# Graph attention, third layer: masking half of the tiles behind the exponential on GpSimd

**Profiler page.** One profiled execution on the slowest core, in us unless ns is written; L12 is line 12 of the kernel. 1 busy time (PEld: TensorE's weight loads), 2 busy tenths in 40 slices (PEclk: granted clock), 3 DMA queues, 4 the chain that ended last, 5 costly groups with the idle time before them and its releaser, 6 DMA issues.

```text
span 3642.7 us, 53154 instructions
## 1 busy us (share of the span) xinstructions
PE 2619.6 (72%) x16733; PEld 1240.9 (34%) x16837; DVE 2418.4 (66%) x6917; ACT 1664.0 (46%) x1869; POOL 793.6 (22%) x642
## 2 busy tenths in 40 slices
PE   3667965788757877569786697856967669667695
PEld 1242332423424234242333333333333333424334
DVE  4785567855677656776567765776656766578664
ACT  1453534644446444354443454544544536346352
POOL 1340024300243002330133301332014320143101
PEclk8877988889878898778897798977989779887797
DMA  2001000010000100001000010000000000000100
GB/s 70 7 1 36 1 7 6 1 36 1 7 6 1 36 1 7 6 6 31 1 7 6 11 26 1 7 6 17 20 1 7 7 21 15 1 7 1 28 9 6
DMA packets 47317, 43.19 MB, mean 12 GB/s; under 512 B 14576, under 2 KB 33648, under 8 KB 47024
## 3 DMA queue, kind: packets, MB, share of 16 engines
q1 hardware_dynamic: 47024, 39.57, 4.4%
HBM read 10.03 MB, written 4.19 MB: 4 GB/s over the span
## 4 chain that ended last, share of the span: by engine, by line
issue 55%; PE 18%; DVE 12%; POOL 10%; ACT 4%; POOLq 0%; DVEq 0%; ACTq 0%; another core or an unknown queue 0%
PE ps L1434 4%; DVE maps L908 2%; PE ps L1207 2%; PE ps L1179 2%; PE ps L1169 2%; PE ps L1160 2%; POOL rstd L384 2%; POOL bufd L414 1%; DVE maps L872 1%; PE ps L1271 1%; ACT maps L545 1%; PE ps L1221 1%; POOL arena L439 1%; POOL arena L436 1%; POOL arena L440 1%
## 5 line engine op out<-in xcount | busy, mean ns | idle before, releaser
L1003 DVE CUSTOM_DVE_ANT_0 junk<-ps,block_n 128x512 bf16<-128x512 f32 x1024 | 664.2, 686 | 368.9 <-issue 363.7
L578 ACT ACTIVATE maps<-ps 128x1024 f32<-128x1024 f32 x512 | 522.4, 1024 | 423.9 <-PE ps L1342 389.2
L532 ACT ACTIVATE parts<-maps,sd 128x1024 bf16<-128x1024 f32 x384 | 412.2, 1138 | 209.2 <-DVE maps L872 203.2
L1321 PE MATMUL ps<-arena 96*128 96x512 bf16 x1024 | 424.2, 417 | 109.5 <-DMA arena<-ones_b 78.7
L384 POOL TENSOR_TENSOR rstd<-mv,neg_half 128x4 f32<-128x4 f32 x96 | 95.7, 1011 | 1634.3 <-DVE mv L748 1634.3
L1340 PE MATMUL ps<-arena 97*128 97x512 bf16 x1024 | 398.4, 389 | 22.6 <-ACT arena L568 18.2
L908 DVE SCALAR_TENSOR_TENSOR maps<-ps,limit_t 128x1024 f32<-128x1024 f32 x256 | 301.6, 1220 | 89.0 <-PE ps L1207 87.8
L1342 PE MATMUL ps<-block_t,neg_ident_b 128*128 128x512 bf16 x920 | 355.3, 386 | 0.0
L545 ACT ACTIVATE maps<-maps 128x1024 f32<-128x1024 f32 x256 | 269.9, 1057 | 152.6 <-DVE maps L908 147.6
L1286 PE MATMUL ps<-arena,maps 128*128 128x102 bf16 x4096 | 254.3, 217 | 110.8 <-DVE maps L875 61.5
L872 DVE TENSOR_TENSOR maps<-parts,block_t 128x1024 bf16<-128x1024 bf16 x384 | 305.3, 853 | 15.7 <-ACT parts L532 8.9
(11 more groups left out here) (222 smaller groups left out, 3969.3 us busy)
## 6 DMA issues: line engine op xcount, KB each, us to landing
arena<-parts SPq DMA_DIRECT2D x768, 32.0 KB, 2.0
maps<-in_adj SPq DMA_DIRECT2D x1, 4096.0 KB, 12.9
xin<-in_x SPq DMA_DIRECT2D x8, 512.0 KB, 4.0
out_x<-xr SPq DMA_DIRECT2D x8, 512.0 KB, 3.2
wqkv<-in_L_gnn_w_qkv SPq DMA_DIRECT2D x1, 192.0 KB, 5.1
ffn<-in_L_gnn_w SPq DMA_DIRECT2D x2, 64.0 KB, 3.7
bufd<-in_L_gnn_a SPq DMA_DIRECT2D x1, 128.0 KB, 3.6
brow<-in_L_gnn_ln_g SPq DMA_DIRECT2D x2, 64.0 KB, 5.5
```

What stands on the lines that cost most here:

```text
L532: sign_ready.by(act.activation(sign[:, k % 4, :], src, ACT.Sign, bias=sd[:, jt, nh + h:nh + h + 1]))
L578: p2_ready.by(act.activation(maps[:, n % 4, :].rearrange("p (a n) -> p a n", a=2), ps[:, 2 * (n % 2):2 * (n % 2) + 2, :], ACT.Exp))
L1003: nat_used.by(ve.tensor_tensor_reduce(junk[:, n % 3, :], ps[:, 6 + n % 2, :], block_n[:, it, half * HALF:(half + 1) * HALF], 1.0, -3.0e38, ...
L1321: nat_ps.by(pe.matmul(ps[:, 6 + n % 2, :], stq[0:K2, h, it * P:(it + 1) * P], stk[0:K2, h, half * HALF:(half + 1) * HALF], start=True, sto ...
```

**Starting point.**

| what | before |
|---|---|
| median of 3 runs | 3642.93 us (3641.87 to 3646.18) |
| profiled execution, its own time | 3644.5 us |
| its span | 3642.7 us |
| PE / DVE / ACT / POOL busy in the span | 2619.6 / 2418.4 / 1664.0 / 793.6 us |
| granted TensorE clock, mean of the span | 0.846 |
| first graph, 367 to 382 us, of 15 us: PE, DVE, ACT, POOL busy | 14.47, 9.41, 9.14, 0.00 us |
| granted clock in that stretch | 1.00 |
| one copy of the maximum row, ScalarE (L568) | 1.00 us |
| one copy of a head's context, ScalarE (L582) | 0.58 us |
| values of two tiles, TensorE (L1356), 8 records | 1.06 us |

**Task.**

```python
q, k, v = split(x @ w_qkv)                       # 8 heads of 16
scores = einsum('fnhd,fmhd->fhnm', q, k) / sqrt(16)
scores = where(adj > 0, scores, -1e9)
attn = softmax(scores, axis=-1)
t = einsum('fhnm,fmhd->fnhd', attn, v)
```

**Change tried.**

- In each head, tiles 1, 3, 5 and 7 get no mask matmul. GpSimd multiplies their exponentials with the 0/1 mask, in place.
- So that an unmasked exponential stays finite, it is capped: in tiles 1 and 5 GpSimd takes the minimum with 2^100 ahead of the multiply; in tiles 3 and 7 (all heads but the last) ScalarE runs a Relu of the negated scores and then the exponential of the negated result, two activations in place of one. In the last head tiles 3 and 7 keep the mask matmul.
- Eight exponential buffers in place of four, and the values follow up to five tiles later.
- Natural scores run six pieces ahead of the loop and then two a tile. The maximum row is transposed in bf16 into the banks of the contexts in place of the banks of the natural scores.
- Rows without neighbours: they are no longer covered by the mask matmul in all tiles; the sum of all values (8 matmuls, one copy, one GpSimd multiply) is made once a graph and added to the contexts (one VectorE addition for two heads).
- In the first layer the limits are scaled, so that one constant tensor serves two layers, and the scale goes into the exponential.

```diff
-AHEAD = [3, 3, 3, 3, 2, 2, 0, 0]
+LEAD = 6
+def capped_by_act(n):
+    return n % NT in (3, 7) and n // NT < H1 - 1
+def capped_by_pool(n):
+    return n % NT in (1, 5)
...
 # GpSimd
+                for n in range(H1 * NT):
+                    tile = maps[:, n % 8, :]
+                    if capped_by_act(n) or capped_by_pool(n):
+                        gp.wait_ge(p2_ready.sem, p2_ready.at(b, n + 1))
+                        if capped_by_pool(n):
+                            gp.tensor_tensor(pool_tick[0:1, n % 4:n % 4 + 1], ones[0:1, 0:1], ones[0:1, 0:1],
+                                             ALU.mult)
+                            link(gp.tensor_scalar(tile, tile, BIG, None, ALU.min))
+                        gated.by(gp.tensor_tensor(tile, tile, mask_t[:, n % NT, :], ALU.mult))
...
 # ScalarE
-                        if n >= 4:
-                            act.wait_ge(pv2.sem, pv2.at(b, (n - 4) // 2 + 1))
-                        p2_ready.by(act.activation(maps[:, n % 4, :].rearrange("p (a n) -> p a n", a=2),
-                                                   ps[:, 2 * (n % 2):2 * (n % 2) + 2, :], ACT.Exp))
+                        if n >= 8:
+                            act.wait_ge(pv2.sem, pv2.at(b, (n - 8) // 2 + 1))
+                        tile, scores = maps[:, n % 8, :], ps[:, 2 * (n % 2):2 * (n % 2) + 2, :]
+                        if capped_by_act(n):
+                            capped2.by(act.activation(tile.rearrange("p (a n) -> p a n", a=2), scores, ACT.Relu,
+                                                      scale=-1.0))
+                            act.wait_ge(capped2.sem, capped2.at(b, act_capped(n + 1)))
+                            p2_ready.by(act.activation(tile, tile, ACT.Exp, scale=-1.0))
+                        else:
+                            p2_ready.by(act.activation(tile.rearrange("p (a n) -> p a n", a=2), scores, ACT.Exp))
...
 # TensorE
+                    blocked = not (capped_by_act(n) or capped_by_pool(n))
+                    ins = pe.matmul(ps[:, 2 * (n % 2) + half, :], stk[0:K2 + 1, h, jt * P:(jt + 1) * P],
+                                    stq[0:K2 + 1, h, cols], start=True, stop=not blocked)
+                    if blocked:
+                        ins = pe.matmul(ps[:, 2 * (n % 2) + half, :], neg_ident_b[:, :], block_t[:, jt, cols],
+                                        start=False, stop=True)
...
+                for n in range(H1 * NT):
+                    h, jt = n // NT, n % NT
+                    for half in range(2):
+                        natural_next(2 * NT + LEAD + 2 * n + half)
+                        if n + 1 < H1 * NT:
+                            scores2(n + 1, half)
+                    if jt % 2 and n >= 5:
+                        values2((n - 5) // 2)
+                    if h == H1 - 1 and jt % 2 and jt < NT - 1:
+                        turn_context(jt // 2)
+                    if jt == 5 and h + 1 < H1:
+                        max_row(h + 1)
+                values2(H1 * NT // 2 - 2)
+                values2(H1 * NT // 2 - 1)
```

More of the change, by code:

```diff
@@ L41, with gated_tiles, act_capped @@
 K2 = len(TERMS2) * DH1
-AHEAD = [3, 3, 3, 3, 2, 2, 0, 0]
+LEAD = 6
+MAX_ROOM = 2.0 ** -7
+def capped_by_act(n):
+    return n % NT in (3, 7) and n // NT < H1 - 1
+def capped_by_pool(n):
+    return n % NT in (1, 5)
+def gated_tiles(n):
+    return sum(capped_by_act(k) or capped_by_pool(k) for k in range(n))
+def act_capped(n):
+    return sum(capped_by_act(k) for k in range(n))
 POOL_SPLIT = 5
@@ L90, in program @@
         tick = sb("tick", [1, 4])
+        pool_tick = sb("pool_tick", [1, 4])
         pick = sb("pick", [P, 2, DH0])
@@ L141, in program @@
         mtop = sb("mtop", [P, 2, NT])
+        mlow = sb("mlow", [P, 2, NT])
         mneg = sb("mneg", [P, 2, NT], BF16)
@@ L159, in program, with ctx2 @@
             "p (u n) -> p u n", u=2)
-        ctx2 = maps[:, 4:8, :].rearrange("p t (s n) -> p (t s) n", n=HALF)
+        late2 = parts[:, :, :, :].rearrange("p a b n -> p (a b n)").bitcast(F32).rearrange("p (s n) -> p s n", n=HALF)
+        def ctx2(h):
+            if h >= 5:
+                return late2[:, h - 5, :]
+            return (hT, hT, flat(bufd[:, :, :]), flat(bufd[:, :, :]), flat(bufc[:, :, :]))[h][
+                :, (h % 2) * HALF:(h % 2 + 1) * HALF]
         sign = parts[:, :, :, :].rearrange("p a b n -> p (a b) n")[:, 0:4, :]
@@ L232, in program @@
         csum_out = signal("csum_out", 2)
+        csum2_ps = signal("csum2_ps", 1)
+        csum2_out = signal("csum2_out", 1)
+        lone2_ready = signal("lone2_ready", 1)
         g_ps = signal("g_ps", NT)
@@ L245, in program @@
         p2_ready = signal("p2_ready", H1 * NT)
+        capped2 = signal("capped2", act_capped(H1 * NT))
+        gated = signal("gated", gated_tiles(H1 * NT))
         pv2 = signal("pv2", H1 * NT // 2)
@@ L443, in batch @@
                 add_row(xr, xr, BE2)
+                gp.wait_ge(csum2_out.sem, csum2_out.at(b, 1))
+                lone2_ready.by(gp.tensor_tensor(
+                    lone[:, :, :], empty[:, :].unsqueeze(2).broadcast_to([P, NT, H1 * F1]),
+                    csum[:, :].unsqueeze(1).broadcast_to([P, NT, H1 * F1]), ALU.mult))
+                for n in range(H1 * NT):
[7 more added lines that the diff above has]
+                        gated.by(gp.tensor_tensor(tile, tile, mask_t[:, n % NT, :], ALU.mult))
                 inv_root(4)
@@ L564, in batch @@
                 high_parts()
+                act.wait_ge(csum2_ps.sem, csum2_ps.at(b, 1))
+                csum2_out.by(act.copy(csum[:, :].rearrange("p (h f) -> p h f", f=F1),
+                                      ps[:, 5, 0:H1 * 32].rearrange("p (h f) -> p h f", f=32)[:, :, 0:F1]))
                 for h in range(H1):
@@ L643, in _ @@
             seq(ve.tensor_scalar(empty[:, :], rden[:, 0:NT], 0.0, None, ALU.is_equal))
-            seq(ve.tensor_scalar(block_n[:, :, :], nat01[:, :, :], -1.0, BIG, ALU.add, ALU.mult))
+            seq(ve.tensor_scalar(rden[:, NT:2 * NT], empty[:, :], -BIG, BIG, ALU.mult, ALU.add))
+            for it in range(NT):
+                seq(ve.tensor_scalar(block_n[:, it, :], nat01[:, it, :], -1.0, rden[:, NT + it:NT + it + 1], ALU.add,
+                                     ALU.mult))
             NAT_SET = done[0]
@@ L1012, in minus_max @@
                                           ALU.max))
-                    mneg_ready.by(ve.tensor_scalar(mneg[:, h % 2, :], mtop[:, h % 2, :], -1.0, None, ALU.mult))
+                    link(ve.tensor_scalar(mlow[:, h % 2, :], mtop[:, h % 2, :], MAX_ROOM - 1.0, None, ALU.mult))
+                    mneg_ready.by(ve.scalar_tensor_tensor(mneg[:, h % 2, :], mtop[:, h % 2, :], -MAX_ROOM - 1.0,
+                                                          mlow[:, h % 2, :], ALU.mult, ALU.min))
                 def context(q):
@@ L1023, in context @@
                                                    acc[:, half, :, 0:F1, :], AX.X, ALU.add)
-                    ctx2_nat.by(ins)
+                    reduced = mark(ins)
+                    if q == 0:
+                        ve.wait_ge(lone2_ready.sem, lone2_ready.at(b, 1))
+                    after(reduced)
+                    both = slice(2 * q, 2 * q + 2)
+                    ctx2_nat.by(ve.tensor_tensor(gsum[:, :, both, :], gsum[:, :, both, :],
+                                                 lone[:, :, :].rearrange("p t (h f) -> p t h f", f=F1)[:, :, both, :],
+                                                 ALU.add))
                 for a in range(2 * NT):
@@ L1028, in batch @@
                 minus_max(0)
[L1029 to L1039, removed]
+                for a in range(LEAD):
+                    row_max(1, a)
+                for n in range(H1 * NT):
+                    for k in (2 * NT + LEAD + 2 * n, 2 * NT + LEAD + 2 * n + 1):
+                        if k < H1 * 2 * NT:
+                            row_max(k // (2 * NT), k % (2 * NT))
+                            if k % (2 * NT) == 2 * NT - 1:
+                                minus_max(k // (2 * NT))
+                    if n // NT == H1 - 1 and n % 2 and n % NT < NT - 1:
+                        context(n % NT // 2)
                 context(H1 // 2 - 1)
@@ L1326, in max_row @@
                     pe.wait_ge(mneg_ready.sem, mneg_ready.at(b, h + 1))
+                    if h >= 2:
+                        pe.wait_ge(ctx2_out.sem, ctx2_out.at(b, h - 1))
+                    row = ps[K2:K2 + 1, 4 + h % 2, :].bitcast(BF16)
                     for it in range(NT):
-                        ins = pe.matmul(ps[K2:K2 + 1, 6 + it // 4, (it % 4) * P:(it % 4 + 1) * P],
-                                        mneg[:, h % 2, it:it + 1], ident_b[:, :], start=True, stop=True)
+                        ins = pe.transpose(row[:, it * P:(it + 1) * P], mneg[:, h % 2, it:it + 1], ident_b[:, :])
                     mrow_ps.by(ins)
@@ L1350, in values2 @@
                     pe.wait_ge(p2_ready.sem, p2_ready.at(b, 2 * m + 2))
```

(29 more changed lines are left out.)

43 lines of the change are left out of this document (19 added, 24 removed).

**Effect.** Slower: a run takes 0.76% more time than it did.

The kernel got slower: 3672.19 us (3668.95 to 3674.69, 4 runs) against 3644.55 us in the same comparison, a ratio of 1.0076 with a 95% interval of 1.006 to 1.0092. The profiled execution took 3668.95 us, its span is 3667.1 us.

What follows compares the result with a forecast made beforehand. No engine was full in the third layer; with all four near 12 to 13 us a head, 13.8 us was expected. Gains of 19 and 2 us less 3 were put at 17 us a graph, 136 us for eight: 3507 us, range 3435 to 3610.

Steps and rivals of the forecast that it cites:

- The heads: Third layer, seven heads a graph: 13.8 us a head expected, 2.7 us less, 19 us over seven.
- the sum for TensorE: TensorE's work in a third-layer head: some 14.7 us, less 1.7 us for 8 mask matmuls, leaving about 12.9 us.
- a minimum at 1.2 us: GpSimd in a third-layer head: 1.2 us assumed without a row; four products and two minima make about 12 us.
- the strongest way to the slow side: GpSimd products of 3.8 us, minima of 2.4 us: a head 20 us, kernel near 3840 us; chance of slower 0.12.
- The last head: Last head of a graph's third layer: gains some 2 us, its values no longer waiting for the exponential just made.
- The sum and the later tail: Sum of all values ahead of the third layer's loop, and the later tail: a cost of about 3 us.

**Why the prediction was wrong.**

The forecast was 3507 us, 136 us faster; the kernel took 3672.19 us, slower by 0.76%.

**The main cause of the outcome.** Per graph the change loses 4.64 us ahead of the third layer's loop and 1.90 us in the last head, and gains 3.85 us in the seven heads between: +2.69 us, 21.5 us for eight graphs. The loss ahead of the loop is the sum of all values, which the change needs for nodes without neighbours: eight f32 matmuls that hold TensorE for 4.6 to 6.1 us while VectorE waits for natural scores (the scores with queries on the partitions, from which it takes each query's maximum). With these matmuls moved into a stretch in which TensorE waits for a DMA anyway, the time ahead of the loop fell from 24.24 to 20.39 us, and the kernel took 3651.67 us, a ratio to the kernel before of 1.0015 (0.9998 to 1.0032): no slower any more that could be measured. The other half of the answer is that the heads gained so little that 4.64 us could outweigh it.

**The heads: 19 us forecast, 3.85 us measured.** This step failed, and it was the largest. The forecast added up each engine's work in a head, found 12 to 13 us on all four, and took a head to come out near that, at 13.8 us. It came out at 15.77 us, from 16.31. Part of the miss is the sum for TensorE. With its mask matmuls all back TensorE ran two tiles without a gap in 3.72 us; four such pairs and 0.55 us of transposes for the maximum row are 15.4 us, where the forecast had 14.7, and less 8 masks, 1.75 us, they are 13.7 us and not 12.9. So 13.8 us left no room for any wait, and there were two.

The first is the exchange of natural scores for row maxima. Taking two mask matmuls away, 0.44 us, shortened two tiles only to 3.59 us, since the next natural scores then waited for VectorE to read one of two PSUM banks. This stood right behind the work that was taken off. With each row maximum taken over half of its columns, which leaves out half of VectorE's reading, two tiles took 3.33 us, and with GpSimd's minimum left out they stayed at 3.60 us. The second is the maximum row, for which the forecast counted some 0.5 us of TensorE. The pair of tiles that it falls into took 4.97 us, 1.4 us more than the others, and 4.85 us with GpSimd idle. Only with half the columns and shorter VectorE steps for the maximum row together did a head fall to 14.95 us and the kernel to 3599.94 us, with GpSimd's work untouched; of these 72 us less than the change, about 48 us came from the heads and the rest mostly from the stretch ahead of the loop.

**What gained and what didn't.** With the even natural scores, the eight buffers and the later values, but all masks on TensorE, seven heads took 111.52 us; the full change took 111.19 us, and the kernel before 115.04 us. So the new order of the work brought 3.5 of the 3.85 us, and the masking on GpSimd, the centre of the change, brought 0.33 us there and cost 1.73 us in the last head. The kernel with all masks on TensorE took 3660.23 us, 12 us less than the change.

**GpSimd.** The forecast put a minimum at 1.2 us without a row for it; it takes 2.77 us, more than the 2.13 us of a product with two inputs, so GpSimd has 14.4 us of work in a head and not 12: four products of 2.13 us, two minima and two small products of 0.18 us. The Trainium skill (GPSIMD Engine Reference, 4.1 Engine selection) says that elementwise operations with one input run roughly at line rate there; the measured minimum does not agree. It was tempting to stop at that, as GpSimd is busy for nine tenths of a head and makes up a third of the chain that ended last. But with the minimum left out the kernel took 3703.38 us and a head 16.53 us. What the forecast named as the strongest way to the slow side, products of 3.8 us and minima of 2.4 us, was not it either: the products were faster than forecast.

**What the forecast had not seen at all** is that GpSimd delays VectorE. The three small VectorE steps that turn a head's maxima into the maximum row took 0.17 us each with GpSimd idle. Beside a GpSimd product one of them took 2.14 us, until the product's end, and TensorE, which works in order, stood still for the maximum row. In the change the three take 1.69 us together, with GpSimd's minimum left out 2.35 us. Written as two reductions and two scalings, with one input each, they took 0.94 us, seven heads 1.8 us less, and the kernel 3656.80 us, 15 us less than the change. The Trainium skill (SBUF — State Buffer, SBUF: two separate sides) says that GpSimd and a VectorE operation with two SBUF inputs, or in a mode that uses two ports, exclude each other for a whole instruction. By that rule the small steps wait for a product to end, and the trace agrees, with 2.14 us beside a product of 2.13 us. Beside GpSimd's minimum it does not: there the two-input step took 1.0 us and ended 1.7 us ahead of the minimum's end.

**The last head: a gain of 2 us forecast, a loss of 1.90 us measured.** The forecast had its values no longer wait for the exponential just made; they wait for GpSimd instead: the minimum and the product of tile 5 take 5 us one after the other at the end, and TensorE idles 1.66 us before the last values. Without GpSimd's masking the last head took 21.04 us, against 20.87 us before the change and 22.77 us with it. So the gain of 2 us did not come even then.

**The sum and the later tail: 3 us forecast, 4.64 us measured** for the stretch ahead of the loop alone. The kind of cost was right, its size was not: the granted clock was 0.59 to 0.78 while the sum ran, and its 16 records followed each other at 0.43 us for part of it, against 0.22 us at the higher level. Adding up the forecast's own terms, 19 and 2 less 3, also gives 18 us a graph and not 17; that slip is 8 us of a miss of 165.

Two things stay open: what decides whether the clock falls in a last head, and what a head would take with neither the exchange nor the waits for the maximum row.

**What to carry to other kernels.**

Work taken off an engine is worth what the wait behind it leaves: ask, at the very instruction that would come earlier, which buffer it needs and who still reads it, before engine sums are compared. An idle GpSimd is not free to use beside VectorE: short VectorE steps on the path can wait out a whole GpSimd instruction (2.14 us for a step of 0.17 us here), so they belong in forms that didn't wait, here reductions, or at times when GpSimd is idle. And a small extra computation that a change needs once a graph can cost more than the change gains; put it where the engine waits anyway, ahead of that wait in the engine's own queue.

**What the hardware showed that was not expected.**

- GpSimd's minimum of 128x1024 f32 against a constant takes 2.77 us, its product of two tensors, f32 by bf16, 2.13 us.
- VectorE's scaling of eight numbers a partition, with one input in SBUF, waits beside a GpSimd product too (up to 2.15 us); reductions of 16 numbers stayed at 0.17 us in all three kernels that had them, beside products and minima. Beside GpSimd's minimum a two-input step took about 1.0 us and did not last to the minimum's end, by the profile's spans.
- In the kernel whose sum of values was moved into TensorE's wait, the granted clock fell to 0.70 in one 8 us stretch of the second graph's last head. It stayed at 1.00 in the same stretch of the change, with TensorE busy 5.45 and 5.33 us, and 7.80 and 7.86 us of the 8 us before. Of its two levels, 2.4 and 1.2 GHz, the lower was granted for part of it, and values of two tiles took 1.94 us in place of 1.06 us. That head was 2.8 us longer.
- The sum of all values, eight f32 matmuls of 256 columns, took 4.6 to 6.1 us in the change, with 0.78 to 0.59 of the clock granted while it ran; TensorE had been idle for about 10 us shortly before.
- The unchanged rest of a graph, 289.37 us on average in both kernels, took anything from 286.7 to 291.1 us from graph to graph before, and 288.3 to 291.7 us after. Differences of 2 us in one graph say nothing; means of eight do.
